# Causal masks of the exponentials by GpSimd selects, values two groups later, half loads of queries and keys, and projection sums on GpSimd

### What does this kernel compute?

```
xn   = layernorm(x)                                  # x: 4 x 1024 x 256
q, k = rope(xn @ Wq), rope(xn @ Wk)                  # 32 query maps, 16 key maps, head size 8
v    = xn @ Wv                                       # 8 value heads of size 16
p    = softmax(where(tril, q k^T / sqrt(8), -big))   # causal, T = 1024
attn = p(q1,k1) @ v - lambda_full * p(q2,k2) @ v     # 16 heads
s    = (attn / rms(attn) * rms_w * (1 - LAMBDA_INIT)) @ Wo
# feed-forward: two layers over the same 4096 tokens
gate = xf @ router_W[j] + router_b[j];  two of six experts by gate + gate_bias[j]
xf   = rmsnorm(xf + sum_e weight_e * expert_e(xf) + shared experts(xf)) * norm_w[j]
out  = x + s * silu(xf)
```

### Which lines change?

- In attention, the mask matmul on the score tiles is gone. After the four exponentials of a diagonal group GpSimd sets the entries above the diagonal to zero with one select over 128 x (4 x 128), and the product with the values waits for it. That product comes two groups (eight jobs) after the scores instead of one; the ring of exponentials grows from 8 to 12 tiles.
- Queries and keys of the next unit are loaded in two halves. The first waits only for scores of the first eight groups (32 of 48 jobs) of the unit that used the buffers.
- Each step of the staging of the expert weights, and each token scatter, now stands between two selects in GpSimd's order.
- In the projections the sums and differences of the rotary products, the third bf16 part of each tile, and from the third chunk on the normalized x are computed by GpSimd. The next chunk's matmuls wait for the products instead of the sums. Six inputs that the first matmuls need are waited for apart from the other 21 constants, which are used later.

```diff
...
@@ -45,6 +45,7 @@
 
 GROUPS = [(h, j) for h in range(2) for j in range(4 * (h + 1))]
 JOBS = MAPS * len(GROUPS)
+LATE = GROUPS.index((1, 4))
 
 MAXJ = [(i, 0, m) for i in range(4) for m in range(MAPS)] + \
        [(i, p, m) for i in range(4, 8) for p in range(2) for m in range(MAPS)]
@@ -52,9 +53,10 @@
 assert len(MAXJ) == JOBS
 SRING = 3
 LEAD = 43
-PRING = 8
-SHIFT_B_AT, OT_B_AT, OT_A_AT, SHIFT_A_AT = 9, 13, 25, 28
-OT_EVAC_B_AT, OT_EVAC_A_AT = 4, 20
+PRING = 12
+LAG = 2 * MAPS
+SHIFT_B_AT, OT_B_AT, OT_A_AT, SHIFT_A_AT = 9, 14, 29, 33
+OT_EVAC_B_AT, OT_EVAC_A_AT = 8, 24
 VALUES_AT = 3
 SELECT_AT, RANK_AT, ROUTE_AT = 3, 12, (15, 18, 22, 27, 31, 35, 39)
...
@@ -64,7 +66,8 @@
 assert NBLK <= PAD_BLOCKS and LAYERS * PAD_BLOCKS == PAD_STEP * (UNITS // 2)
 NB = N // P
 REGS = 8
-SEND_FROM, SEND_EVERY = 18, 8
+DIAGS = [g for g, (h, j) in enumerate(GROUPS) if P * j >= C * h]
+SEND_FROM, SEND_EVERY = len(DIAGS) * 15, 2
 
 
 class Steps:
...
@@ -168,7 +171,13 @@
 
         qst1, kst1, qst0, kst0 = carve(rbuf[:, 0:6144].bitcast(BF16), [(2, MAPS, C), (2, T), (2, MAPS, C), (2, T)])
         qst, kst = (qst0, qst1), (kst0, kst1)
-        probs, otsb, ot_e, attn_st, vu2 = carve(fbuf, [(PRING, C), (C,), (16, VD), (2, TB, 2 * VD), (512,)])
+        probs, otsb, ot_e, attn_st, vu2 = carve(fbuf, [(2 * MAPS, C), (C,), (16, VD), (2, TB, 2 * VD), (512,)])
+
+        probs = (probs[:, 0:MAPS], probs[:, MAPS:2 * MAPS], carve(gbuf, [(MAPS, C)])[0])
+        assert len(probs) * MAPS == PRING and JOBS % PRING == 0
+
+        def prob(s):
+            return probs[s // MAPS % len(probs)][:, s % MAPS]
 
         vu = vu2.rearrange("p (a k d) -> p a k d", a=2, k=8)
         mx = sb("mx", [P, 2, 2, 16])
...
@@ -297,13 +307,21 @@
         @block.sync
         def _(sp):
 
+            x_v = t["L0_attn_x"].rearrange("b (h k p) e -> h b p k e", h=2, p=P)
+            sp.dma_start(xin[:, 0], x_v[0, 0]).then_inc(a_xin[0], 16)
             sp.dma_start(wstage[:, 0, :].rearrange("p (k n) -> p k n", k=KT),
                          t["L0_attn_Wq"].rearrange("(k p) n -> p k n", p=P)).then_inc(wraw_in, 16)
             sp.dma_start(wstage[:, 1, 0:KT * P].rearrange("p (k n) -> p k n", k=KT),
                          t["L0_attn_Wk"].rearrange("(k p) n -> p k n", p=P)).then_inc(wraw_in, 16)
-            x_v = t["L0_attn_x"].rearrange("b (h k p) e -> h b p k e", h=2, p=P)
-            for h in range(2):
-                sp.dma_start(xin[:, h], x_v[h, 0]).then_inc(a_xin[h], 16)
+            sp.dma_start(xin[:, 1], x_v[1, 0]).then_inc(a_xin[1], 16)
+            sp.dma_start(cosT, t["rope_cos"]).then_inc(early_in, 16)
+            sp.dma_start(sinT, t["rope_sin"]).then_inc(early_in, 16)
+            sp.dma_start(sgn, t["rope_sign"]).then_inc(early_in, 16)
+            sp.dma_start(wv[:, :, :], t["L0_attn_Wv"].rearrange("(k p) n -> p k n", p=P)).then_inc(early_in, 16)
+            with nc.allow_non_contiguous_dma("router weights"):
+                for j in range(LAYERS):
...
@@ -356,8 +368,10 @@
                 sp.wait_ge(a_vst, c + 1)
                 sp.dma_start(v_scr[t0:t0 + C, KVH * b:KVH * (b + 1)].rearrange("(k p) g d -> p k (g d)", p=P), vst[:, h]).then_inc(a_v_out[h], 16)
 
-            def load_qk(u, par):
+            def load_qk(u, par, reuse=None):
                 for h in range(2):
+                    if reuse is not None:
+                        sp.wait_ge(b_scores, JOBS * reuse - (JOBS - MAPS * LATE if h == 0 else 0))
                     ts = slice(C * h, C * (h + 1))
                     for r in range(PARTS):
 
@@ -379,7 +393,7 @@
                 sp.wait_ge(a_qk_out[h], 16 * 9)
                 sp.wait_ge(a_v_out[h], 16)
             sp.wait_ge(b_zero[0], 1)
-            sp.wait_ge(consts_ready, 7)
+            sp.wait_ge(consts_ready, 6)
             load_qk(0, 0)
             load_v(0, 0)
             for b in range(1, B):
...
                     dst = wk[:, k, s].rearrange("p (d a h) -> p a d h", d=4, a=2)
                     for a in range(2):
                         pool.tensor_copy(dst[:, a], raw[:, a ^ s]).then_inc(wproj_ready, 1)
-            st.done(pool.memset(identb[:, :], 0.0))
-            st.done(pool.memset(maskq[:, :], 0.0))
-            st.done(pool.memset(maskk[:, :], 0.0))
-            st.done(pool.memset(before[:, :], 1.0))
-            pool.memset(onesb[:, :], 1.0).then_inc(consts_ready, 1)
-            pool.memset(epow, -0.5).then_inc(consts_ready, 1)
-            st.done(pool.memset(vu[:, :, :, :], 0.0))
-            st.wait()
-            pool.affine_select(out=identb[:, :], in_=identb[:, :], pattern=[[-1, P]], compare_op=ALU.not_equal,
-                               fill=1.0, base=0, channel_multiplier=1).then_inc(consts_ready, 1)
-
-            pool.affine_select(out=maskq[:, :], in_=maskq[:, :], pattern=[[-1, P]], compare_op=ALU.is_ge,
-                               fill=NEG, base=0, channel_multiplier=1).then_inc(consts_ready, 1)
...
+                pool.wait_ge(a_rstd, c - 1)
+                for k in range(TB):
+                    pool.tensor_scalar(xw[:, TB * c + k, 0:E], xin[:, h, k], mv[:, h, k, 0:1], rst[:, h, k:k + 1],
+                                       ALU.subtract, ALU.mult).then_inc(a_normed, 1)
+
+            def constants():
+                st.done(pool.memset(identb[:, :], 0.0))
+                st.done(pool.memset(maskq[:, :], 0.0))
+                st.done(pool.memset(before[:, :], 1.0))
+                pool.memset(onesb[:, :], 1.0).then_inc(consts_ready, 1)
+                pool.memset(epow, -0.5).then_inc(consts_ready, 1)
+                st.done(pool.memset(vu[:, :, :, :], 0.0))
+                st.wait()
+                pool.affine_select(out=identb[:, :], in_=identb[:, :], pattern=[[-1, P]], compare_op=ALU.not_equal,
+                                   fill=1.0, base=0, channel_multiplier=1).then_inc(consts_ready, 1)
+
...
+
+
+            for c in range(NCH):
+                for tile in range(3):
+                    add(c, tile)
+                low_part(c, c % 2, 0)
+                low_part(c, c % 2, 1)
+                if c + 2 < NCH:
+                    normed(c + 2, c % 2)
+                low_part(c, c % 2, 2)
+                if c == 0:
...
                 pool.dma_start(WD[:, e], matrix(down_w[e])).then_inc(wdown_in, 16)
-            for e in range(NE):
-
-                for s, w in enumerate((up[e], gate_w[e])):
-                    if e > 0:
-                        pool.wait_ge(wstage_used[s], 16 * e)
-                    pool.dma_start(wstage[:, s].rearrange("p (k n) -> p k n", k=KT), matrix(w)
-                                   ).then_inc(wstage_in[s], 16)
+            def stage(e, step):
                 raw = [wstage[:, s].rearrange("p (k n) -> p k n", k=KT) for s in range(2)]
-                pool.wait_ge(wstage_in[0], 16 * (e + 1))
-                pool.tensor_copy(WZH[:, :, e, 0:E], raw[0]).then_inc(wup_split, 1)
-                pool.wait_ge(wup_split, 2 * e + 1)
-                pool.tensor_tensor(WZL[:, :, e, 0:E], raw[0], WZH[:, :, e, 0:E].bitcast(F32), ALU.subtract
-                                   ).then_inc(wup_split, 1)
-                pool.wait_ge(wup_split, 2 * e + 2)
-                pool.dma_start(WZH[:, :, e, E:2 * E].bitcast(F32), raw[0]).then_inc(wstage_used[0], 16)
-                pool.wait_ge(wstage_in[1], 16 * (e + 1))
-                pool.dma_start(WZL[:, :, e, E:2 * E].bitcast(F32), raw[1]).then_inc(wstage_used[1], 16)
-
-            def send_x(j):
-                pool.wait_ge(r_slots, j + 1)
-                for blk in range(NB):
-                    for a in range(2):
-                        if j == 0:
-                            pool.wait_ge(b_exp, JOBS * SEND_FROM + SEND_EVERY * (2 * blk + a))
-                        pool.indirect_dma_start(
-                            xs_scr, bass.IndirectOffsetOnAxis(ap=slots[:, a, blk:blk + 1], axis=0), xw[:, blk, 0:E + 16], None
-                        ).then_inc(x_sent[blk // TB], 16)
+                if step == 0:
+                    for s, w in enumerate((up[e], gate_w[e])):
+                        if e > 0:
+                            pool.wait_ge(wstage_used[s], 16 * e)
+                        pool.dma_start(raw[s], matrix(w)).then_inc(wstage_in[s], 16)
+                elif step == 1:
+                    pool.wait_ge(wstage_in[0], 16 * (e + 1))
+                    pool.tensor_copy(WZH[:, :, e, 0:E], raw[0]).then_inc(wup_split, 1)
+                elif step == 2:
+                    pool.wait_ge(wup_split, 2 * e + 1)
+                    pool.tensor_tensor(WZL[:, :, e, 0:E], raw[0], WZH[:, :, e, 0:E].bitcast(F32), ALU.subtract
+                                       ).then_inc(wup_split, 1)
+                else:
+                    pool.wait_ge(wup_split, 2 * e + 2)
+                    pool.dma_start(WZH[:, :, e, E:2 * E].bitcast(F32), raw[0]).then_inc(wstage_used[0], 16)
+                    pool.wait_ge(wstage_in[1], 16 * (e + 1))
```

(214 more changed lines are left out.)

27 lines of the change are left out of this document (7 added, 20 removed).

### Where does the old version spend its time?

The page is one execution under the profiler, slowest core; times in us unless marked ns, Lnnn a source line. Parts: engine busy times, 40 slices in busy tenths (PEclk is TensorE's granted clock), DMA queues, the critical chain, the costliest instruction groups (busy, mean ns, idle before and its releaser), DMA issues. The chain is left out here.

```text
span 2205.5 us, 43586 instructions
## 1 busy us (share of the span) xinstructions
PE 1963.3 (89%) x12836; PEld 1211.5 (55%) x12836; DVE 1461.3 (66%) x3504; ACT 1080.1 (49%) x2554; POOL 451.3 (20%) x427
## 2 busy tenths in 40 slices
PE   5888898998999999999999998898899999899964
PEld 3543444444444444444444446676678878688853
DVE  6998778788878878887887824444357764333344
ACT  2324666666666666666666653333333322244433
POOL 1014100000000001111110003666610027333333
PEclk9876999999999999999999998999999999899987
DMA  3445312211121122322222112333222014222276
GB/s 100 138 123 162 87 51 61 63 41 47 49 62 57 30 68 71 89 74 59 81 80 75 48 30 64 100 104 106 95 76 66 20 62 147 90 90 89 89 263 209
DMA packets 205012, 188.40 MB, mean 85 GB/s; under 512 B 92360, under 2 KB 184824, under 8 KB 204408
## 3 DMA queue, kind: packets, MB, share of 16 engines
q1 hardware_dynamic: 185864, 137.95, 21.5%
q0 software_dynamic: 15888, 46.16, 6.0%
q10 hardware_dynamic: 3168, 3.15, 0.5%
HBM read 117.97 MB, written 86.51 MB: 93 GB/s over the span
## 5 line engine op out<-in xcount | busy, mean ns | idle before, releaser
L1579 DVE TENSOR_REDUCE mx<-ps 128x1 f32<-128x512 f32 (+3 forms) x1536 | 765.6, 549 | 193.7 <-PE ps L786 157.3
L1221 ACT ACTIVATE fbuf<-ps 128x512 f32<-128x512 f32 (+3 forms) x1536 | 688.2, 493 | 412.8 <-PE ps L801 301.0
L782 PE MATMUL ps<-rbuf 72*128 72x512 bf16 (+3 forms) x1536 | 515.1, 339 | 76.1 <-DMA rbuf<-k_scr 65.7
L798 PE MATMUL ps<-rbuf 75*128 75x512 bf16 (+3 forms) x1536 | 513.4, 337 | 18.3 <-DMA rbuf<-mrows 17.2
L813 PE MATMUL ps<-fbuf 128*32 128x512 f32 (+3 forms) x3072 | 339.1, 514 | 0.1
L798 PEld LDWEIGHTS ps<-rbuf 75*128 75x128 bf16 x1536 | 152.2, 99 | 330.5 <-ACT fbuf L1221 208.7
L646 POOL DMA_INDIRECT xs_scr<-xw,slots x128 | 124.7, 974 | 944.2 <-ACT fbuf L1221 884.2
L782 PEld LDWEIGHTS ps<-rbuf 72*128 72x128 bf16 x1536 | 154.4, 101 | 179.4 <-issue 79.8
L786 PE MATMUL ps<-maskq,identb 128*128 128x128 bf16 x1024 | 232.6, 227 | 0.0
L801 PE MATMUL ps<-maskk,identb 128*128 128x128 bf16 x1024 | 230.2, 225 | 0.0
L654 POOL DMA_INDIRECT y_scr<-wstage,bidx x138 | 137.5, 997 | 408.1 <-ACT wstage L1287 384.5
(11 more groups left out here) (221 smaller groups left out, 2713.3 us busy)
## 6 DMA issues: line engine op xcount, KB each, us to landing
xs_scr<-in_pad SPq DMA_DIRECT2D x16, 1360.0 KB, 6.1
gbuf<-xs_scr SPq DMA_DIRECT2D x138, 136.0 KB, 2.1
rbuf<-q_scr SPq DMA_DIRECT2D x192, 96.0 KB
gbuf<-y_scr SPq DMA_DIRECT2D x16, 1024.0 KB, 6.7
rbuf<-k_scr SPq DMA_DIRECT2D x192, 48.0 KB
q_scr<-gbuf SPq DMA_DIRECT2D x48, 128.0 KB
a_scr<-fbuf SPq DMA_DIRECT2D x64, 64.0 KB, 2.1
gbuf<-a_scr SPq DMA_DIRECT2D x8, 512.0 KB, 4.4
```

The lines of the kernel that those rows point to most:

```text
L782: ins = pe.matmul(o, qst[par][0:PROWS, i // 4, m, P * (i % 4):P * (i % 4 + 1)], kst[par][0:PROWS, m % 2, 512 * piece:512 * piece + width], ...
L798: ins = pe.matmul(o, kst[par][0:SROWS, m % 2, P * j:P * (j + 1)], qst[par][0:SROWS, h, m, t0:C], start=True, stop=not diag)
L1221: act.activation(probs[:, s % PRING, t0:C], ps[:, s % SRING, t0:C], ACT.Exp, scale=SCALE).then_inc(b_exp, 1)
L1579: dve.tensor_reduce(mx[:, i // 4, piece, n:n + 1], ps[:, SRING + s % SRING, 0:width], AX, ALU.max, negate=True).then_inc(b_maxed, 1)
```

### How long did it take before?

| what | value |
|---|---|
| time, median of 3 runs | 2208.88 us (2204.28 to 2209.08) |
| the profiled execution: its time, its span | 2207.45 us, 2205.5 us |
| TensorE busy (matmuls) | 1963.3 us, 89% |
| TensorE weight loads | 1211.5 us, 55% |
| VectorE busy | 1461.3 us, 66% |
| ScalarE busy | 1080.1 us, 49% |
| GpSimd busy | 451.3 us, 20% |

### What was predicted before the run?

TensorE was taken to set attention's pace (busy 277 of 300 us), VectorE that of the projections. 2209 - 65 - 30 - 15 = 2099 us, put at 2105 for losses to VectorE and the score banks; 2070 to 2145 us, 8 times in 10.

### Faster or slower?

The kernel now needs 4.8% less time.

The changed kernel takes 2103.02 us (median of 10 runs, 2095.97 to 2114.94) against 2208.98 us of the kernel before (10 runs). The ratio is 0.9523, with a 95% interval of 0.9497 to 0.9549: about 106 us by the medians. The profiled execution has a span of 2110.3 us, 95.2 us less than before. It took 2112.1 us, so it is one of the longer ones; executions of the changed kernel differ by up to 19 us, and the longer ones have the lower granted TensorE clock over the whole run (0.944 to 0.945 at 2112 us and more, 0.951 to 0.952 in four of 2096 to 2105 us).

What follows compares the result with a forecast made beforehand.

Steps and rivals of the forecast that it cites:

- Half loads: Attention, start of each unit: TensorE's wait for keys and queries goes, 31 times 2.1 us, about 65 us.
- No mask matmuls: Attention: 32 mask matmuls a unit at 0.06 us, 61 us at most; half counted because VectorE's reduces set the pace, 30 us.
- Selects off the path: Attention: values two groups later leave the selects seven jobs, about 5 us, so they delay nothing.
- The feared end: Attention: late or VectorE-slowing selects make values wait about 0.5 us in 256 diagonal groups, 128 us, ending at 2225 us; slower 0.04.
- Projections: Projections: a third of VectorE's work moves to GpSimd, TensorE becomes the limit, 13 us, plus an earlier start: 15 us together.

### Why was the prediction right, and where its steps were wrong?

The prediction was 2105 us with a range of 2070 to 2145 us; the kernel takes 2103.0 us. The main cause is the loading of the next unit's queries and keys in two halves. Put into the kernel before alone, it brings the time from 2212.5 to 2122.7 us; taken out of the changed kernel alone, it puts the time at 2202.7 us where the change has 2103.0 us. The time forecast was good in part by luck: of its three terms one was too small and two were too large, and they add up to 110 us where 106 us were measured. The half loads alone gave 90 us instead of 65, and all the rest of the change gave 20 us (2122.7 to 2103.0 us) instead of 45.

- **Half loads, forecast 65 us.** The mechanism was right: TensorE stood about 2.1 us at the start of each unit until keys had landed, 65.7 us in all, and this row is 4.5 us after. The size was off: the term is worth 90 us added alone and 100 us when undone. The failed step is that the term priced the wait by its own row only, 31 times 2.1 us. Behind some of these waits TensorE's granted clock is 0.50 (1.2 GHz) for 3.5 to 7 us, and there eight value matmuls take 1.94 us instead of 1.06 us. Between 400 and 1200 us that follows 7 of 23 waits of the kernel before, and 19 of 23 in the changed kernel with whole loads, which agrees with undoing costing more than adding gives; why it follows one wait and not another stays open. The average clock of 0.97 in attention, which stood in the rows read beforehand, was the trace of it. At half the clock the 40.5 us of those 7 stretches lose at most 20 us, some 27 us when scaled to 31 waits (an estimate), and the half loads alone gave 24 us more than the wait's row. With whole loads and ten extra matmuls that keep TensorE busy while it waits, the clock stays at 1.00 and the kernel takes 2166.2 us. So of the 99.7 us that undoing the half loads costs, 36.5 us come back when the engine is kept busy, and the other 63.2 us are the wait itself, with whatever the extra matmuls cost.
- The Trainium skill, page "TensorE: Matmul & The Clock Gate", section "HAM oscillation — how this bites in real kernels", describes a kernel whose waits for operands lower the clock again in every tile. These traces agree in part: the granted clock fell to 0.50 behind waits and stayed at 1.00 where they were filled, but in the kernel before it fell behind only 7 of 23.
- **No mask matmuls, forecast 30 us.** Too large. With the mask matmuls back and the selects out, and nearly everything else as changed, the kernel takes 2111.4 us against 2103.0 us, a difference of 8.4 us that the spread of the runs hardly separates. The step counted half of the 61 us that TensorE spends on them, 0.06 us each. VectorE, which was named as the limit of some jobs, is busy 267.5 of 300 us after the change and leaves little of TensorE's saved time to gain. The 8.4 us are net of what the selects cost VectorE: two of its small operations, one of each for every half unit, take together 302 ns longer (below), 19 us over 64 halves (an estimate) if all of it were seen. That was not tried by itself.
- **Selects off the path.** The step said that values two groups later leave each select about 5 us. Right: with the values only one group after the scores the kernel takes 2113.2 us, with an interval that overlaps the change's, and from 400 to 1170 us ScalarE gets through 1213 instructions against 1212. The feared end, values waiting 0.5 us in each of 256 diagonal groups, did not come (its 2225 us is also not quite its own sum, 2099 + 128 = 2227 us). The later values bring nothing that these runs can separate.
- **Projections, forecast 15 us.** Wrong. The start did come earlier, by 10.8 us (the first projection matmul at 12.5 instead of 23.3 us, since the first x is loaded ahead of the weights and most constants are no longer waited for), but a chunk takes 16.9 us instead of 15.3 us, and seven of them give it back: attention's scores start 0.8 us earlier. The step took VectorE's busy share, 38.1 of 40 us, as the limit and let GpSimd's share of the work cost nothing. A chunk is a chain of product, sum, high part, rest, middle part and third part over three engines, and GpSimd takes 1.27 to 1.65 us for a sum of VectorE's 0.69 us. ScalarE's waits for the sums and the rests were 57.0 us before (52.7 and 4.3 us) and are 75.1 us after (45.0 and 30.1 us). With this arithmetic back on VectorE and the early inputs kept, chunks come every 15.6 us and attention's scores start at 159.7 us, 7.8 us earlier than in the change; the time, 2097.2 us, has an interval that overlaps the change's. That the move costs time in this stage is shown; that the chain is the reason is read from the waits.

### What carries over to other kernels?

Price an idle stretch of TensorE by its wait and by what the granted clock does behind it: look at the clock in narrow windows after several of its repeats, since some may be followed by a lowered clock and others not, and compare one matmul group's duration there and elsewhere. Here a wait whose row said 66 us was worth 90 us, and starting the first half of a load a third of an iteration earlier was most of the fix. A saved instruction is worth little where the next engine is nearly full. Before moving arithmetic from a full engine to a slower one, follow the chain that one tile takes through all engines, not only the busy shares.

### What did the runs show of the hardware?

The selects lengthen some of VectorE's small operations. L1652 subtracts two SBUF tiles, L1660 takes one SBUF tile and a scalar for each partition, and L1650 reads PSUM and one SBUF tile. Groups by line and form on VectorE, 300 to 600 us, of the change (mean ns is the number after the busy time):

```profile
L1652 DVE TENSOR_TENSOR mrows<-mrest,mrows 16x128 bf16<-16x128 f32 x19 | 8.5, 448 | 0.6
...
L1660 DVE TENSOR_SCALAR rec<-rec,small 128x8 f32<-128x8 f32 x19 | 7.0, 366 | 0.7
...
L1650 DVE TENSOR_TENSOR mrest<-ps,mrows 16x128 f32<-16x128 f32 x19 | 5.3, 278 | 0.6
```

Before, the three took 280, 232 and 278 ns, and with the selects taken out and the mask matmul back the first two take 280 and 232 ns again. The operation that reads PSUM and one SBUF tile keeps its time. With the values one group after the scores, where the evacuations and turns stand at other jobs, the first takes 398 ns and the second 232 ns, so the placement of the operations matters; that it is a matter of which one meets a select is likely but not shown. The Trainium skill, page "SBUF — State Buffer", section "SBUF: two separate sides", says that VectorE with two SBUF inputs and a GpSimd operation that reads SBUF, as the select does, take a shared pair of ports in turn, each for a whole instruction; the first of these operations agrees, with its 448 against 280 ns. Why the second also grows no run separates.
